# Sum of x from a transposed copy on ScalarE inside the loop, late column means on ScalarE, ln_b added from a later part of the program

### What is the reference?

```
Wh = x @ W
e = Wh @ a_src + (Wh @ a_dst).T
e = where(e > 0, e, 0.2 * e)
e = where(adj > 0, e, -9e15)
h_attn = softmax(e, axis=1) @ Wh
h_enh = silu(ln(Wh @ fe1_w + fe1_b)) @ fe2_w + fe2_b
B, C, dt = split(Wh @ W_bcdt + b_bcdt, 3)
ab = softmax(dt + A, axis=1) * B @ abp_w + abp_b
h_part, z = split((Wh * ab) @ W_hz + b_hz, 2)
hs = (h_part * silu(z) + h_part * D) @ out_w + out_b
hs = hs * (1 + C @ cp_w + cp_b)
g = sigmoid(silu(ln([h_attn, hs] @ g1_w + g1_b)) @ g2_w + g2_b)
fused = g * h_attn + (1 - g) * hs + h_enh
out = layernorm(x + ln(fused))
```

### Which lines change?

The sum of x is no longer made by TensorE in set-up. The host also gives x transposed, as 16 slices of 128 features by 1024 nodes (512 KB each, 8.4 MB); in the loop SyncE loads them through two slots, and ScalarE sums each along its rows (accum_out), at every second tile from tile 25 on. Behind the loop the two columns of sums are turned into a row over all partitions by two matmuls against the identity, and ScalarE copies them from PSUM. The seven reductions for the column means of the late weights and biases move from VectorE to ScalarE, where they become eight passes with accum_out. The additions of ln_b are in the last part's program of GpSimd. The set-up uses all 8 PSUM banks in turn, where it used 7.

```diff
-XSUM_BANK = BANKS - 1
+SLICE = M
+SLICES = FK * N // SLICE
-    BANK[_job] = [(_at + _i) % XSUM_BANK for _i in range(JOB_BANKS.get(_job[0], 1))]
+    BANK[_job] = [(_at + _i) % BANKS for _i in range(JOB_BANKS.get(_job[0], 1))]
...
             sp.wait_ge(sem["d_made"], (c - X_SLOTS + 1) * SCAN)
-            sp.wait_ge(sem["x_summed"], c - X_SLOTS + 1)
             scan(c)
...
-        def x_sum(c):
-            if c == 0:
-                pe.wait_ge(sem["one"], 1)
-            pe.wait_ge(sem[f"in_x{c % X_SLOTS}"], 16 * (c // X_SLOTS + 1))
-            for k in range(SCAN):
-                last = nc.tensor.matmul(ps[:, XSUM_BANK, 0:F], one.broadcast_to([P, P]), x_sb[:, c % X_SLOTS, k],
-                                        start=(c == 0 and k == 0), stop=(c == TILES // SCAN - 1 and k == SCAN - 1))
-            last.then_inc(sem["x_summed"], 1)
-        project(0), wd_row(), dt(0), b_part(0), project(1), dt(1), s_row(0), dt_turn(0), b_part(1), s_row(1), dt_turn(1), x_sum(0), a_turn(0)
-        c_row(0), c_row(1), x_sum(1), a_turn(1), x_sum(2), abp(0), x_sum(3), abp(1), hz(0, 0), hz(0, 1), x_sum(4), hz(0, 2), hz(0, 3), x_sum(5)
-        hz(1, 0), hz(1, 1), x_sum(6), out_part(0), hz(1, 2), hz(1, 3), x_sum(7), out_part(1)
+        project(0), wd_row(), dt(0), b_part(0), project(1), dt(1), s_row(0), dt_turn(0), b_part(1), s_row(1), dt_turn(1), a_turn(0)
+        c_row(0), c_row(1), a_turn(1), abp(0), abp(1), hz(0, 0), hz(0, 1), hz(0, 2), hz(0, 3)
+        hz(1, 0), hz(1, 1), out_part(0), hz(1, 2), hz(1, 3), out_part(1)
...
-        act.wait_ge(sem["x_summed"], TILES // SCAN)
-        nc.scalar.copy(keep["xsum"][:, :], ps[:, XSUM_BANK, 0:F]).then_inc(sem["xsum"], 1)
...
     def first_free(eng):
         eng.wait_ge(sem["abp_mm"], GROUPS * FK)
         eng.wait_ge(sem["d_made"], TILES)
-        eng.wait_ge(sem["x_summed"], TILES // SCAN)
...
+    LATE_CHUNK, OWN_CHUNK, SLICE_CHUNK, MEANS_TILE = ADJ + 2, ADJ + 12, ADJ + 10, 2 * ADJ + 12
+    HIGH_TILE, LOW_TILE, SLICE_TILE = MEANS_TILE + 8, MEANS_TILE + 10, MEANS_TILE + 5
...
+            i = c - SLICE_CHUNK
+            if i in range(SLICES):
+                if i >= 2:
+                    sp.wait_ge(sem["x_slice"], i - 1)
+                sp.dma_start(xt_slot[:, i % 2], d["xt_slices"][i]).then_inc(sem[f"in_slice{i % 2}"], 16)
...
-        pool.wait_ge(sem["in_own"], 48)
-        for s in range(STRIPS):
-            nc.gpsimd.tensor_tensor(keep["x_own"][:, s], keep["x_own"][:, s], keep["ln_b"][:, :], ALU.add).then_inc(sem["xb"], 1)
...
+        def late_mean(t):
+            i = t - MEANS_TILE
+            if i not in range(SUMS):
+                return
+            act.wait_ge(sem["in_late"], 96)
+            if i < GK + FK:
+                high, _, values, mean = late_part(i)
+            else:
+                high, values, mean = keep["g2_w_hi"][:, 2 * (i - GK - FK):2 * (i - GK - FK) + 2], bias_rows[:, i - GK - FK].rearrange("p (a f) -> p a f", a=2), means[:, i:i + 1]
+            nc.scalar.activation(high, values, ACT.Copy, scale=-1.0 / G1, accum_out=mean).then_inc(sem["late_sums"], 1)
+
+        def x_slice(t):
+            i, odd = divmod(t - SLICE_TILE, 2)
+            if odd or i not in range(SLICES):
+                return
+            act.wait_ge(sem[f"in_slice{i % 2}"], 16 * (i // 2 + 1))
+            nc.scalar.activation(xt_slot[:, i % 2], xt_slot[:, i % 2], ACT.Copy, accum_out=xpart[:, i:i + 1]).then_inc(sem["x_slice"], 1)
+            if i == SLICES - 1:
+                act.wait_ge(sem["x_slice"], SLICES)
+                for k in range(FK):
+                    a, b = k * SLICES // FK, (k + 1) * SLICES // FK
+                    nc.scalar.activation(xpart[:, a:b], xpart[:, a:b], ACT.Copy, accum_out=xpart[:, SLICES + k:SLICES + k + 1]).then_inc(sem["x_column"], 1)
...
                 w_high(t)
                 if t + 2 < TILES:
                     g_high(t + 2)
-                late_high(t)
+                late_mean(t), late_high(t), x_slice(t)
...
-        def late_means(i):
-            dve.wait_ge(sem["in_late"], 96)
-            if i < GK:
-                nc.vector.tensor_reduce(means[:, i:i + 1], raw["g1_w"][:, i], AX.X, ALU.add).then_inc(sem["late_sums"], 1)
-            elif i < GK + FK:
-                nc.vector.tensor_reduce(means[:, i:i + 1], raw["fe1_w"][:, i - GK], AX.X, ALU.add).then_inc(sem["late_sums"], 1)
-            else:
-                nc.vector.tensor_reduce(means[:, GK + FK:GK + FK + 2], bias_rows, AX.X, ALU.add).then_inc(sem["late_sums"], 1)
...
+        def own_rows():
+            pool.wait_ge(sem["in_own"], 48)
+            for s in range(STRIPS):
+                nc.gpsimd.tensor_tensor(keep["x_own"][:, s], keep["x_own"][:, s], keep["ln_b"][:, :], ALU.add).then_inc(sem["xb"], 1)
...
+        own_rows(), square_sum(0), square_sum(1), inverse_std(0), inverse_std(1), square_sum(2), inverse_std(2), square_sum(3), inverse_std(3), square_sum(4)
...
+        def x_row():
+            pe.wait_ge(sem["x_column"], FK)
+            for k in range(FK):
+                last = nc.tensor.matmul(ps[:, k, COLS - P:COLS], keep["xpart"][:, SLICES + k:SLICES + k + 1].broadcast_to([P, P]), ident[:, :], start=True, stop=True)
+            last.then_inc(sem["x_row"], 1)
...
+        act.wait_ge(sem["x_row"], 1)
+        act.wait_ge(sem["den"], 2)
+        for k in range(FK):
+            nc.scalar.copy(keep["xsum"][:, k * P:(k + 1) * P], ps[:, k, COLS - P:COLS]).then_inc(sem["xsum"], 1)
...
             dve.wait_ge(sem["tile_mm"], TILES)
+            dve.wait_ge(sem["x_row"], 1)
...
-            dve.wait_ge(sem["xsum"], 1)
+            dve.wait_ge(sem["xsum"], FK)
```

More of the change, by code:

```diff
@@ L136, in build @@
     d = dict(
-        x_chunks=given("x_chunks", [P, TILES, F]), adj_chunks=given("adj_chunks", [CHUNKS, P, CHUNK, M], I32),
+        x_chunks=given("x_chunks", [P, TILES, F]), xt_slices=given("xt_slices", [SLICES, P, SLICE]), adj_chunks=given("adj_chunks", [CHUNKS, P, CHUNK, M], I32),
         xt_own=given("xt_own", [FK, P, M]), x_own=given("x_own", [STRIPS, P, F]), wt=given("wt", [F, F]),
@@ L154, in build @@
             d=sb("d_all", [P, TILES]), q=sb("q_all", [P, TILES]), f=sb("f_all", [P, TILES]), dsh=sb("dsh", [P, TILES]),
-            ext=sb("ext", [P, 2]), flag=sb("flag", [P, 1], I32), minus_half=sb("minus_half", [P, GS]), tiny=sb("tiny", [P, 16]), loc=sb("loc", [P, 3]), xsum=sb("xsum", [P, F]), rng=sb("rng", [P, 8]),
+            ext=sb("ext", [P, 2]), flag=sb("flag", [P, 1], I32), minus_half=sb("minus_half", [P, GS]), tiny=sb("tiny", [P, 16]), loc=sb("loc", [P, 3]), xsum=sb("xsum", [P, F]), xpart=sb("xpart", [P, SLICES + FK]), rng=sb("rng", [P, 8]),
             W_hi=sb("W_hi", [P, FK, F], F32R))
@@ L212, in before @@
     tiny = keep["tiny"]
-    cpb, D_col, c0, wc, cdot, in512, one = (tiny[:, a:b] for a, b in ((0, 1), (1, 2), (2, 3), (3, 5), (8, 9), (9, 10), (10, 11)))
+    cpb, D_col, c0, wc, cdot, in512 = (tiny[:, a:b] for a, b in ((0, 1), (1, 2), (2, 3), (3, 5), (8, 9), (9, 10)))
     dt_b = early("dt_b", [P, 1])
@@ L595, in vector @@
         nc.vector.memset(in512, 1.0 / DI).then_inc(sem["in512"], 1)
-        nc.vector.memset(one, 1.0).then_inc(sem["one"], 1)
         low_W(), xt_low(0), wh_low(0), xt_low(1), dt_bias(), wh_low(1), c_weights(), maximum(0), scores(0), shares(0), scores(1), maximum(1), scores(2)
@@ L637, in attend @@
     g_hi, g_lo = ring("g_hi", [P, GR, FE], F32R), ring("g_lo", [P, GR, FE], F32R)
+    xt_slot = ring("xt_slot", [P, 2, SLICE])
+    xpart = keep["xpart"]
     for n, (k, c) in LATE.items():
@@ L664, in attend @@
     keep["late_parts"] = LATE_PARTS = GK + FK + 2 + FK
-    keep["late_sums"] = SUMS = GK + FK + 1
-    LATE_CHUNK, OWN_CHUNK, MEANS_TILE = ADJ + 2, ADJ + 12, 2 * ADJ + 12
-    HIGH_TILE, LOW_TILE, OWN_TILE = MEANS_TILE + 8, MEANS_TILE + 10, 2 * OWN_CHUNK
+    keep["late_sums"] = SUMS = GK + FK + 2
+    LATE_CHUNK, OWN_CHUNK, SLICE_CHUNK, MEANS_TILE = ADJ + 2, ADJ + 12, ADJ + 10, 2 * ADJ + 12
+    HIGH_TILE, LOW_TILE, SLICE_TILE = MEANS_TILE + 8, MEANS_TILE + 10, MEANS_TILE + 5
     def first_free(eng):
@@ L748, in tensor @@
             for s in range(STRIPS):
-                if begin and s == XSUM_BANK:
-                    pe.wait_ge(sem["xsum"], 1)
                 if begin and s in BANK["out", 1]:
@@ L787, in late_high @@
             high, _, values, mean = late_part(i)
-            act.wait_ge(sem["late_sums"], SUMS + 1)
+            act.wait_ge(sem["late_sums"], SUMS)
             if mean is not None:
@@ L844, in g_low, with late_low @@
                 op0=ALU.mult, op1=ALU.subtract).then_inc(sem["g_lo"], 1)
-        def late_means(i):
-            dve.wait_ge(sem["in_late"], 96)
-            if i < GK:
-                nc.vector.tensor_reduce(means[:, i:i + 1], raw["g1_w"][:, i], AX.X, ALU.add).then_inc(sem["late_sums"], 1)
-            elif i < GK + FK:
-                nc.vector.tensor_reduce(means[:, i:i + 1], raw["fe1_w"][:, i - GK], AX.X, ALU.add).then_inc(sem["late_sums"], 1)
-            else:
```

(14 more changed lines are left out.)

### Where does the old version spend its time?

One profiled execution on the slowest core, in us unless ns is written; L12 is line 12 of the kernel. 1 busy time (PEld: TensorE's weight loads), 2 busy tenths in 40 slices (PEclk: granted clock), 3 DMA queues, 4 the chain that ended last, 5 costly groups with the idle time before them and its releaser, 6 DMA issues.

```text
span 408.4 us, 6936 instructions; the slowest of 8 cores (399.0 to 408.4 us)
## 1 busy us (share of the span) xinstructions
PE 360.7 (88%) x2560; PEld 336.0 (82%) x2560; DVE 313.6 (77%) x544; ACT 199.4 (49%) x328; POOL 67.3 (16%) x69
## 2 busy tenths in 40 slices
PE   2999999995699999898879998999998999999740
PEld 1667888883699999888879998999998999999730
DVE  2369886473899878999999999999973435338996
ACT  3662343043455353643636556455535584588712
POOL 0104024020000000000450000000002223227642
PEclk9999999998699999999989999999999999999985
DMA  7893350004999899973946656467000000000002
GB/s 202 270 311 109 126 185 0 2 0 130 327 325 261 151 341 305 322 250 139 342 145 236 223 177 246 167 223 256 2 3 2 0 2 2 0 2 2 1 26 77
DMA packets 22181, 60.14 MB, mean 147 GB/s; under 512 B 2048, under 2 KB 15232, under 8 KB 17024
## 3 DMA queue, kind: packets, MB, share of 16 engines
q1 hardware_dynamic: 22144, 59.67, 45.0%
HBM read 58.61 MB, written 1.05 MB: 146 GB/s over the span
## 4 chain that ended last, share of the span: by engine, by line
PE 47%; DVE 25%; DMA 13%; issue 10%; ACT 2%; POOL 2%; SPq 1%; DVEq 0%; POOLq 0%
DVE ring_w_lo L836 9%; DMA ring_x_in<-x_chunks 9%; DVE ring_m L830 8%; PE ps L126 8%; PE ps L128 7%; PE ps L127 7%; PE ps L406 7%; PE ps L758 6%; PE ps L755 4%; PE ps L754 4%; DMA ring_adj<-adj_chunks 2%; PE ps L341 2%; DMA early_xt_raw<-xt_own 1%; PE ps L1095 1%; DVE ring_g_lo L843 1%
## 5 line engine op out<-in xcount | busy, mean ns | idle before, releaser
L754 PE MATMUL ps<-ring_g_hi,ring_w_hi 128*128 128x258 f32 x512 | 128.3, 287 | 7.4 <-DVE ring_g_lo L843 5.5
L755 PE MATMUL ps<-ring_g_lo,ring_w_hi 128*128 128x258 f32 x512 | 127.9, 286 | 0.0
L754 PEld LDWEIGHTS ps<-ring_g_hi,ring_w_hi 128*128 128x128 f32 x512 | 99.0, 193 | 8.5 <-issue 8.5
L779 ACT ACTIVATE ring_w_hi<-ring_m 128x1024 fp32r<-128x1024 f32 x64 | 67.8, 1059 | 73.4 <-DVE ring_m L830 73.4
L755 PEld LDWEIGHTS ps<-ring_g_lo,ring_w_hi 128*128 128x128 f32 x512 | 99.1, 193 | 0.0
L830 DVE SCALAR_TENSOR_TENSOR ring_m<-he,q_all,ring_adj 128x1024 f32<-128x1024 f32 x64 | 82.5, 1290 | 5.9 <-DMA ring_adj<-adj_chunks 5.9
L758 PE MATMUL ps<-ring_g_hi,ring_w_lo 128*128 128x258 f32 x512 | 74.5, 288 | 7.9 <-DVE ring_w_lo L836 7.6
L836 DVE SCALAR_TENSOR_TENSOR ring_w_lo<-ring_m,ring_w_hi 128x1024 fp32r<-128x1024 f32 x64 | 78.7, 1231 | 0.0
L758 PEld LDWEIGHTS ps<-ring_g_hi,ring_w_lo 128*128 128x128 f32 x512 | 66.7, 192 | 10.9 <-DVE ring_w_lo L836 10.9
L773 ACT ACTIVATE ring_g_hi<-ring_x_in,f_all 128x258 fp32r<-128x258 f32 x64 | 32.0, 501 | 30.3 <-DMA ring_x_in<-x_chunks 19.1
L843 DVE SCALAR_TENSOR_TENSOR ring_g_lo<-ring_x_in,f_all,ring_g_hi 128x258 fp32r<-128x258 f32 x64 | 32.0, 500 | 6.7 <-ACT ring_g_hi L773 6.7
(11 more groups left out here) (204 smaller groups left out, 642.4 us busy)
## 6 DMA issues: line engine op xcount, KB each, us to landing
ring_adj<-adj_chunks SPq DMA_DIRECT2D x32, 1024.0 KB, 9.2
early_x_sb<-x_chunks SPq DMA_DIRECT2D x8, 1024.0 KB, 7.8
ring_x_in<-x_chunks SPq DMA_DIRECT2D x32, 256.0 KB, 8.4
early_xt_raw<-xt_own SPq DMA_DIRECT2D x4, 256.0 KB, 6.3
long_W_hz_raw<-W_hz SPq DMA_DIRECT2D x1, 1024.0 KB, 12.7
late_g_w_raw<-g_w SPq DMA_DIRECT2D x1, 1024.0 KB, 13.1
late_fe_w_raw<-fe_w SPq DMA_DIRECT2D x2, 512.0 KB, 18.5
late_x_own<-x_own SPq DMA_DIRECT2D x1, 1024.0 KB, 8.1
```

Source lines behind the costliest of these rows:

```text
L754: nc.tensor.matmul(ps[:, s, 0:FE], w, g_hi[:, t % GR], start=begin, stop=False)
L755: nc.tensor.matmul(ps[:, s, 0:FE], w, g_lo[:, t % GR], start=False, stop=False)
L779: nc.scalar.activation(w_hi[:, t % WS], m[:, t % MS], ACT.Relu).then_inc(sem["w_hi"], 1)
```

### What were the times without the change?

| | |
|---|---|
| time, median of 3 runs | 410.07 us (409.59 to 437.5) |
| the profiled execution's own time | 410.29 us |
| its span on the slowest core (core 5) | 408.4 us; the other cores 399.0 to 407.4 us |
| busy, TensorE matmul | 360.7 us (88%) |
| busy, VectorE | 313.6 us (77%) |
| busy, ScalarE | 199.4 us (49%) |
| busy, GpSimd | 67.3 us (16%) |
| DMA | 60.14 MB, mean 147 GB/s |

### Faster or slower?

The edit saved 3.2% of the run time.

The changed kernel takes 396.79 us (median of 4 runs, 394.34 to 398.42) against 409.88 us for the kernel before. The ratio is 0.9678, 95% interval 0.9609 to 0.9747: about 3% faster. One run of the kernel before, 437.5 us, was in the chip's slower state, which is why the ratio, made of the others, is not quite that of the two medians. The profiled execution took 395.83 us, with a span of 394.0 us on its slowest core (core 7), against 408.4 us.

A forecast was written before the change was run, and what follows sets the result against it. The prediction took VectorE's own work as the bound in set-up and VectorE as the full engine in the loop: 410 − 13 (set-up) − 5.5 (column means) + 3 (loads) + 1 (behind the loop) = 395.5, say 396 us, range 388 to 404.

The forecast's parts named there:

- 13 us of set-up come back, not 27: Set-up: removing TensorE's 27.6 us sum of x releases only VectorE's idle time before its last score, 13 us.
- The column means give 5.5 us of the loop: Loop: VectorE is full, so seven column means moved to ScalarE take 5.5 us off.
- The slices' loads cost 3 us: Loop: the slices' new 8.4 MB bring traffic to 326 GB/s and may hold the loop; charged 3 us.
- ScalarE stalls at each slice: Loop: late slices stall in-order ScalarE 1.5 us at each of sixteen, 24 us, about 418 us; slower by over 2%: 0.04.
- ln_b moves nothing: GpSimd: the ln_b additions keep their place in its order, so they move nothing.
- 1 us behind the loop: Behind the loop: a small matmul and two copies now stand before the numerators, costing 1 us.
- The sum: Whole kernel: 410 − 13 − 5.5 + 3 + 1 = 395.5, say 396 us.

### Why was the prediction right, and where its terms missed?

The main cause: **TensorE had 27.6 us of matmuls for the sum of x in set-up, and taking them away lets the loop start 11.35 us earlier** (101.55 to 90.20 us, mean of the cores). With the sum cut to one of its 64 tiles in the kernel before and nothing moved into the loop, the loop started at 90.7 us and the kernel took 396.75 us against 408.88 us, ratio 0.972; the whole change has 0.968. (The loop is counted from VectorE's first weight tile to its first instruction behind the loop; all such times are means of the cores of one execution.) The work inside the loop nearly pays for itself and hardly moves the total.

- **"13 us of set-up come back, not 27."** Right in what is released, 1.65 us too high in what comes of it. The prediction took VectorE's idle time before its last score as what could be given back, and the rest of VectorE's time as its own work, which stays. The idle time did come free: on core 5, from 20 us to the last score, it fell from 18.7 to 5.2 us, 13.5 us, with the two large waits of 5.15 and 7.03 us and the small ones ahead of them. But the scores grew from 28.3 to 30.5 us in the two pages. GpSimd's subtraction over 128x1024 ran inside VectorE's wait of 5.15 us before; now a score runs beside it, and takes 2.60 us where its neighbours take 0.41. The rows, before (core 5) and after (core 7); all eight cores show the same:

```profile
61.65 2.40 POOL L279 TENSOR_TENSOR long_out_w_lo<-long_out_w_raw,long_out_w_hi 128x1024 fp32r<-128x1024 f32 x1 [6.18 <-ACT long_out_w_hi L417]
64.76 0.75 DVE L575 SCALAR_TENSOR_TENSOR long_sz<-ps,columns_sb,long_sz 128x512 f32<-128x512 f32 x1 [5.15 <-POOL long_sz L283]
...
56.28 2.62 POOL L279 TENSOR_TENSOR long_out_w_lo<-long_out_w_raw,long_out_w_hi 128x1024 fp32r<-128x1024 f32 x1 [2.46 <-ACT long_out_w_hi L407]
56.58 2.60 DVE L527 SCALAR_TENSOR_TENSOR early_junk<-early_x_sb,early_wd 128x256 f32<-128x256 f32 x1
59.12 0.08 DVE L527 DVE_READ_ACCUMULATOR early_junk<-early_x_sb,early_wd 128x1 f32 x1
59.12 0.41 DVE L527 SCALAR_TENSOR_TENSOR early_junk<-early_x_sb,early_wd 128x256 f32<-128x256 f32 x1
```

Two runs show that VectorE now sets the pace. With half of each score's work gone, 8.6 us of VectorE's time, the loop started 7.0 us earlier still. With four of TensorE's eight pieces put back, 13.8 us, it started only 2.45 us later, so the first half of TensorE's work for the sum had mostly filled waits. TensorE's granted clock fell from between 0.97 and 1.00 to between 0.72 and 0.86, by core, in the window from 32 to 44 us, where it now has gaps (part of the window at the lower of its two levels, 1.2 GHz), but that does not set the end: less VectorE work would not help then.
- **"The column means give 5.5 us of the loop."** Right: moved alone, they made the loop 5.2 us shorter (202.0 to 196.8 us) and the kernel 404.64 us, ratio 0.9895. VectorE was busy 79.93 of 80 us in that stretch, so what leaves it comes off the time. The gain stands where the means had been: from weight tile 19 to 31 the kernels with the means on VectorE took 39.2 and 39.4 us, those without 34.1 to 35.1 us.
- **"The slices' loads cost 3 us."** Size off: about half of that or less. With 14 of the 16 loads left out the kernel took 395.16 us against 396.79 us and its loop 198.1 against 200.0 us, but two executions with all loads and the same loop took 198.1 and 199.4 us, so neither figure resolves it. From tile 27 to 35 the kernel took 27.6 us without the loads and 28.4 to 29.3 us in the three with them: 0.8 to 1.7 us. The mechanism, loads that may hold the loop, was also only half right. It is not the bytes: the loop carried 298 GB/s from 170 to 250 us, and from tile 35 on it ran as fast as with no slices at all (83.6 us to tile 63 in both). It is one place: the third slice is issued behind the 1 MB load of x_own and a wait for the column means, and ScalarE, in order, stops up to 6.4 us for it, and up to 3.2 us for the fourth.
- **"ScalarE stalls at each slice" (the way to slower, 418 us).** Did not happen: ScalarE waited for two to five slices on each core, 4.1 to 10.4 us in all, and TensorE saw at most 3.6 us of one such wait. A slice is issued about four tiles ahead, and four tiles take 10.9 us (twelve took 32.8); the slices landed 8.3 us after their issue in the median, so most came in time, although that is longer than the 6 to 8 us of the prediction.
- **"ln_b moves nothing."** Right, for its place: GpSimd made the additions in the loop as soon as x_own had landed, before and after, at about 200 and 184 us. The prediction did not see that they cost: from tile 31 to 35 the kernel before took 15.4 us and the kernel after 17.2, but with x_own loaded later, so that the additions ran elsewhere, 12.2 us. VectorE's instructions took 1.76 us beside them instead of 1.28. Most of it is moved and not saved: that kernel needed 3.0 us more from tile 51 to 63, where its additions ran.
- **"1 us behind the loop."** Nearly: the last part is 0.77 us longer, and VectorE's first instruction behind the loop now also waits for the small matmuls, 0.60 us in the trace below, which falls into the loop's count (from the start of tile 63 to its end 9.0 us instead of 8.5): about 1.3 us. The timeline of all engines behind the loop, kernel after:

```profile
292.73 0.60 PE L1064 MATMUL ps<-ident,xpart 128*128 128x128 f32 x4
293.44 0.17 DVE L1214 TENSOR_SCALAR gate_none<-ps 128x8 f32<-128x8 f32 x1 [3.63 <-PE ps L1064]
293.64 0.16 DVE L1216 SCALAR_TENSOR_TENSOR gate_wsum<-gate_none,ps 128x8 f32<-128x8 f32 x1
...
293.89 0.43 ACT L1201 COPY xsum<-ps 128x128 f32<-128x128 f32 x2 [7.11 <-DVE gate_wsum L1216]
294.36 3.22 DVE L1223 SCALAR_TENSOR_TENSOR gate_num<-xsum,gate_none,ps 128x256 f32<-128x256 f32 x8 [0.32 <-ACT xsum L1201]
```

- **The sum.** Forecast 396 us, measured 396.79. Part of that is luck of two misses: set-up gave 1.65 us less than forecast, the slices' loads cost 1 to 2 us less. Tile 19 starts 53.4 to 55.2 us after tile 0 in the eight kernels, none of which changes the loop ahead of it, and this scatter of up to 2 us isn't assigned to any cause.

Loading x_own behind the slices took 393.53 us, ratio 0.9596, though its interval (0.9513 to 0.9678) overlaps the changed kernel's (0.9609 to 0.9747). That it is the load's place, the wait ahead of it or the additions that follow it was not told apart: a run with the additions alone held back was not made.

### To carry to other kernels

When an engine is full in a stretch, its removable work is worth only as much as the next engine's idle time there: sum the waits of the next one ahead of its last result, not the work removed. Then look at what other engines did inside those waits: when the waits close, that work runs beside the next engine's, and can slow it. An addition on an idle engine can still cost the full one: look at the mean time of the full engine's instructions beside it, as well as at its waits. And a load that an in-order engine needs should not be issued behind a large one that nobody needs yet.

### What did the runs show of the hardware?

GpSimd's tensor_tensor on SBUF and VectorE's instructions with two tensors from SBUF slow each other. In the loop, beside GpSimd's additions of 128x256, the step is the same in the kernel before and in the one with x_own loaded later: 128x1024 goes from 1.27 to 1.76 us, 128x258 from 0.47 to 0.95 us. GpSimd's own addition took 0.99 us on average where ScalarE's stall left VectorE idle for part of it, 1.33 us in the kernel before, where it did not. In set-up, beside one long GpSimd instruction, VectorE lost far more: a score of 0.41 us took 2.60 us beside a subtraction of 2.62 us, and 4.73 us beside one of 4.63 us (128x2048, kernel before). The Trainium skill, SBUF — State Buffer, section "Who interferes with whom", states that a VectorE instruction with two SBUF inputs contends with a GpSimd instruction that reads SBUF. The traces agree that they contend; the loss they show is about 0.5 us for each VectorE instruction beside the short additions, and nearly the whole GpSimd instruction beside the long ones.

The all-reduce over partitions is drawn with 0.37 us in the traces, but between the last value it needs and VectorE's use of its result lie 5 us (88.81 to 93.88 us before): the chain calls 2.66 us of it "issue". Neither the change nor any run here shortened it. It also holds the loop's loads: they wait for two small GpSimd memsets that stand behind it in GpSimd's program, and the first load of adj is issued 0.62 us after its end on each core (at 83.37 us on core 7 after, where the first weight tile starts at 91.60 us). Whether the loop would start earlier with the memsets put ahead of the all-reduce was not run.
